# Audio-tower attention on eight cores: two steps per TensorE turn, another order of the first transfers, unread matmuls in the ramp

**Trace summary.** One profiled execution on the slowest core, in us unless ns is written; L12 is line 12 of the kernel. 1 busy time (PEld: TensorE's weight loads), 2 busy tenths in 40 slices (PEclk: granted clock), 3 DMA queues, 4 the chain that ended last, 5 costly groups with the idle time before them and its releaser, 6 DMA issues.

```text
span 338.6 us, 5695 instructions; the slowest of 8 cores (332.1 to 338.6 us)
## 1 busy us (share of the span) xinstructions
PE 304.8 (90%) x1787; PEld 233.8 (69%) x1787; DVE 216.0 (64%) x590; ACT 169.0 (50%) x478; POOL 153.6 (45%) x133
## 2 busy tenths in 40 slices
PE   1699999999999999478899999999999999999980
PEld 1588788788888887443775676777677776666770
DVE  0496999295545003388344777878788888875655
ACT  3315361403030002468339867888688877544562
POOL 1466503594993000340733484449443954444310
PEclk9999999999999999659655999999999999999996
DMA  7945014504011000001788988997899988863013
GB/s 183 235 132 200 0 29 167 194 20 176 0 47 48 3 1 2 2 0 60 220 228 242 289 242 257 298 283 242 258 277 302 275 251 252 260 189 124 1 40 84
DMA packets 44043, 51.74 MB, mean 153 GB/s; under 512 B 3959, under 2 KB 42198, under 8 KB 42894
## 3 DMA queue, kind: packets, MB, share of 16 engines
q1 hardware_dynamic: 43490, 51.12, 51.1%
q10 hardware_dynamic: 524, 0.25, 0.3%
HBM read 27.76 MB, written 18.86 MB: 138 GB/s over the span
## 4 chain that ended last, share of the span: by engine, by line
PE 29%; DMA 16%; ACT 6%; DVE 5%; issue 2%; SPq 1%; DVEq 0%; ACTq 0%
PE o_p L1200 12%; DMA scratch_scores<-raw_sb 9%; DMA bd<-scratch_scores 6%; PE e_p L1182 6%; PE s_p L1153 4%; PE o_p L1169 2%; ACT e_sb L1266 2%; PE raw_p L1135 1%; ACT parts L805 1%; PE raw_p L1219 1%; PE raw_p L1212 1%; ACT raw_sb L1252 1%; DVE y L1349 1%; DMA q_stack<-parts 1%; PE raw_p L1126 1%
## 5 line engine op out<-in xcount | busy, mean ns | idle before, releaser
L1105 POOL TENSOR_TENSOR e_sb<-e_sb,inverse 128x504 f32<-128x504 f32 x64 | 66.0, 1035 | 68.5 <-DVE inverse L1321 67.2
L385 PE MATMUL gram_p<-x_parts 128*128 128x512 f32 x336 | 83.2, 356 | 0.0
L1266 ACT ACTIVATE e_sb<-x_neg,neg_max 128x252 f32<-128x252 f32 x128 | 63.5, 499 | 29.8 <-DVE neg_max L1332 26.9
L1200 PE MATMUL o_p<-e_t,v_sb 128*32 128x128 f32 x512 | 67.5, 275 | 3.9 <-DVE y L1349 2.9
L385 PEld LDWEIGHTS gram_p<-x_parts 128*128 128x128 f32 x336 | 62.9, 188 | 11.0 <-issue 0.9
L318 POOL TENSOR_TENSOR x_raw<-x_raw,m_rows 128x3200 f32<-128x3200 f32 (+2 forms) x6 | 43.8, 7306 | 43.8 <-DMA x_raw<-in_x_rest 33.2
L1200 PEld LDWEIGHTS o_p<-e_t,v_sb 128*32 128x32 f32 x512 | 50.8, 109 | 14.8 <-issue 9.0
L1332 DVE CUSTOM_DVE_ANT_0 x_neg<-s_p,bd 128x252 f32<-128x252 f32 x128 | 48.2, 414 | 18.5 <-DMA bd<-scratch_scores 11.7
L388 PE MATMUL gram_p<-x_parts 128*128 128x512 f32 x112 | 44.3, 395 | 0.0
L1182 PE MATMUL e_p<-ident,e_sb 128*128 128x128 f32 x256 | 42.2, 288 | 0.5 <-POOL e_sb L1105 0.5
L1252 ACT ACTIVATE raw_sb<-raw_p 128x272 f32<-128x272 f32 x112 | 37.8, 387 | 9.6 <-PE raw_p L1126 9.2
(11 more groups left out here) (178 smaller groups left out, 348.6 us busy)
## 6 DMA issues: line engine op xcount, KB each, us to landing
scratch_scores<-raw_sb SPq DMA_DIRECT2D x32, 544.0 KB, 7.8
bd<-scratch_scores SPq DMA_DIRECT2D x32, 504.0 KB, 5.7
x_raw<-in_x_rest SPq DMA_DIRECT2D x4, 1600.0 KB, 8.3
q_stack<-parts SPq DMA_DIRECT2D x24, 128.0 KB, 6.6
x_raw<-in_x_rest SPq DMA_DIRECT2D x1, 1536.0 KB, 10.3
x_in<-in_x_own SPq DMA_DIRECT2D x2, 512.0 KB, 9.1
x_raw<-in_x_rest SPq DMA_DIRECT2D x1, 768.0 KB, 7.6
p_stack<-pos_parts SPq DMA_DIRECT2D x24, 32.0 KB, 1.8
```

The costliest lines, as they stand in the source:

```text
L385: nc.tensor.matmul(gram_p[bank][:, 0:2 * lags * s.D], high, data[:, t + lag:t + lag + lags, :, :].rearrange("p t a c -> p (t a c)"), start ...
L1105: nc.gpsimd.tensor_tensor(data, data, inverse[:, n % E_SLOTS, :].unsqueeze(2).to_broadcast([s.TT, 2, s.T]), ALU.mult).then_inc(normed, 1)
L1200: last = nc.tensor.matmul(o_p[rows, place:place + s.TT], v_sb[:, b, j, head // 2, cols], e_t[:, n % 2, c:c + s.TT], start=(j == 0), stop=( ...
L1266: nc.scalar.activation(e_sb[:, n % E_SLOTS, a, 0:s.T], x_neg[:, n % 2, a, :], ACT.Exp, scale=-1.0, bias=neg_max[:, n % 2, a:a + 1], accum_ ...
```

**Starting point.**

- Time, median of 3 runs: 341.03 us (340.62 to 342.34)
- Profiled execution, its own time: 340.45 us
- Its span on the slowest core: 338.6 us (cores: 332.1 to 338.6)
- TensorE busy, matmuls: 304.8 us (90%)
- VectorE busy: 216.0 us (64%)
- ScalarE busy: 169.0 us (50%)
- GpSimd busy: 153.6 us (45%)
- Transposed weights copied by VectorE (L991): 56 copies of 684 ns
- Positions added and maximum taken (L1332): 128 operations of 414 ns
- Scores stored to DRAM: 32 transfers of 544 KB, median 7.8 us to landing
- Shifted scores loaded: 32 transfers of 504 KB, median 5.7 us to landing

**Task.**

```python
def reference(x, ...):                      # x: 64 x 256 x 128, float32
    h = _L0_tok_ref(x, W, b, gamma, beta)   # 64 x 252 x 128
    h = h + _L0_attn_ref(_layernorm(h), pos_emb, Wq, bq, ...)
    h = h + _L0_ffn_ref(_layernorm(h), ...)
    return h

def _tdnn(x, W, b, gamma, beta):            # convolution over 5 frames
    y = conv_general_dilated(x, K, (1,), 'VALID', ...) + b
    mean = jnp.mean(y, axis=(0, 1))         # over all 64 sequences
    var = jnp.mean(jnp.square(y - mean), axis=(0, 1))
    y = (y - mean) * (gamma * rsqrt(var + EPS)) + beta
    return relu(y)

def _L0_attn_ref(x, ...):                   # 8 heads of 16
    q, k, v = x @ Wq + bq, x @ Wk + bk, x @ Wv + bv     # split by head
    p = pos_emb @ Wp + bp                               # 511 positions
    matrix_bd = matmul(q + pos_bias_v, p.T)
    matrix_bd = rel_shift(matrix_bd)[:, :, :, :T] * scale
    scores = matmul(q + pos_bias_u, k.T) * scale + matrix_bd
    attn = softmax(scores, axis=-1)
    return matmul(attn, v) @ Wo + bo

def _L0_ffn_ref(x_bd, ...):
    ...
    out = x                                 # adds to columns 128 and up only,
    out = out.at[..., OUTPUT_LO:OUTPUT_LO + 16].add(2.0 * oh_lo)
    ...
    return out                              # and x has columns 0 to 127
```

**Patch.** TensorE takes two steps per turn: the scores of two steps, then two transposes, then two products with the values. ScalarE and VectorE follow in pairs. `e_sb` has five slots for three. `e_t`, the transposed weights in SBUF, has four slots for two and lies in `xn_t`, which is no longer read by then. The inverse of the first sum of a pair is taken in that pair's own turn on VectorE.
SyncE issues the sixth store (`c = 5`) ahead of the loads of the second half-head, and the keys of head 1 and the queries of head 2 later.
In `project_block` TensorE gets matmuls whose results nobody reads: three of 512 columns ahead, one of 256 behind each transpose of `h` and behind the first of `xn`, and two of 512 at the end, behind the cutting of the queries.

```diff
--- before.py
+++ after.py
@@ -738,6 +738,9 @@
 
         @block.tensor
         def _(pe):
+            def keep_busy(columns):
+                nc.tensor.matmul(k_p[0][:, 0:columns], ident[:, :], y[:, 0:columns], start=True, stop=True)
+
             def turn_h(n):
                 pe.wait_ge(h_ready, n + 1)
                 if n == 0:
@@ -767,16 +770,25 @@
                 nc.tensor.matmul(bank[:, 0:NT], w_heads[:, i, :], xn_t[:, n, :], start=True, stop=True)\
                   .then_inc(projected[i], 1)
 
+            for _ in range(3):
+                keep_busy(s.NP)
             for n in range(s.PAIRS):
                 turn_h(n)
+                keep_busy(s.TP)
             for n in range(s.PAIRS):
                 turn_xn(n)
+                if n == 0:
+                    keep_busy(s.TP)
                 if n:
                     project(QUERIES, n - 1)
             project(QUERIES, s.PAIRS - 1)
 
             for n in range(s.PAIRS):
                 project(KEYS, n)
+            pe.wait_ge(high_cut[QUERIES], s.PAIRS)
+            pe.wait_ge(low_cut[QUERIES], s.PAIRS)
+            for _ in range(2):
+                nc.tensor.matmul(q_p[0][:, 0:s.NP], ident[:, :], y[:, 0:s.NP], start=True, stop=True)
 
         @block.scalar
         def _(act):
@@ -875,7 +887,8 @@
     RAW_SLOTS = 6
     RAW_BANKS = 3
     BUFFERS = 4
-    E_SLOTS = 3
+    E_SLOTS = 5
+    T_SLOTS = 4
     QUARTERS = 4
     LAST = QUARTERS - 1
     WIDE = 4 * s.TT
@@ -885,7 +898,7 @@
     RESIDUAL_BESIDE = (N - 10, N - 8, N - 6)
     LAST_ADDED = (N // 2 - 5, N // 2 - 4, N // 2 - 1, N // 2)
     MOMENTS_BESIDE = (N - 3, N - 1)
-    PROJECT_BESIDE = (N - 5, N - 3, N + 3)
+    PROJECT_BESIDE = (N - 5, N - 3)
     KEYS_OF = (PARTS, s.T - PARTS)
     OUT_ROWS = (((0, s.TT),), ((0, 112), (112, s.T - s.TT)))
     with ExitStack() as ctx:
@@ -897,7 +910,7 @@
         e_sb = sb("e_sb", [s.TT, E_SLOTS, 2, EW])
         e_sum = sb("e_sum", [s.TT, E_SLOTS, 2])
         inverse = sb("inverse", [s.TT, E_SLOTS, 2])
-        e_t = sb("e_t", [PARTS, 2, 2 * s.TP])
+        e_t = xn_t[:, 0:T_SLOTS, :]
         warm = sb("warm", [PARTS, 1])
         stats = sb("stats4", [s.TT, s.BLOCKS, 6])
         mv = sb("mv4", [s.TT, s.BLOCKS, 2])
@@ -987,8 +1000,8 @@
 
         def copy_weights(op, engine, n, done):
             engine.wait_ge(e_turned, n + 1)
-            wait(engine, o_ready, n - 1)
-            op(e_t[:, n % 2, :], e_p[n % 2][:, :]).then_inc(done, 1)
+            wait(engine, o_ready, n - T_SLOTS + 1)
+            op(e_t[:, n % T_SLOTS, :], e_p[n % 2][:, :]).then_inc(done, 1)
 
         def raw_bank(q):
             return first_p[q % len(first_p)] if q < FIRST else raw_p[jobs.index(q) % RAW_BANKS]
@@ -1059,18 +1072,23 @@
 
 
             for c in range(CHUNKS * HALVES):
-                store_raw(c)
+                if c != 5:
+                    store_raw(c)
                 half, late = divmod(c, CHUNKS)
                 if c == CHUNKS - 1:
                     load_keys(0)
                 if half >= 1 and late == 0:
+                    if half == 2:
+                        store_raw(c + 1)
                     load_bd(half - 1, 0)
                     load_bd(half - 1, 1)
+                elif half >= 1:
+                    pair, rest = divmod(half, 4)
                     if half == 1:
                         load_keys(1)
-                elif half >= 1:
-                    pair, rest = divmod(half, 4)
-                    if rest in (1, 2) and 2 * pair + rest + 1 < s.H:
+                    if half == 2:
+                        load_queries(2)
+                    if rest in (1, 2) and 2 * pair + rest + 1 < s.H and half != 1:
                         load_queries(2 * pair + rest + 1)
             load_bd(HALVES - 1, 0)
             load_bd(HALVES - 1, 1)
@@ -1198,7 +1216,7 @@
                     for j in range(2):
                         c = s.TP * j + s.TT * i
                         last = nc.tensor.matmul(o_p[rows, place:place + s.TT], v_sb[:, b, j, head // 2, cols],
-                                                e_t[:, n % 2, c:c + s.TT], start=(j == 0), stop=(j == 1))
+                                                e_t[:, n % T_SLOTS, c:c + s.TT], start=(j == 0), stop=(j == 1))
                 last.then_inc(o_ready, 1)
 
             def residual(f):
@@ -1226,20 +1244,30 @@
                     project_values(VALUES_AFTER.index(q))
             wait_copied(pe, FIRST)
             scores(0)
-            for n in range(N + 4):
-                if n + 1 < N:
-                    scores(n + 1)
-                if 2 <= n < N + 2:
+            scores(1)
+            for n in range(0, N, 2):
+                if n + 2 < N:
+                    scores(n + 2)
+                    scores(n + 3)
+                if n >= 2:
                     turn_weights(n - 2)
-                if 4 <= n < N + 4:
+                    turn_weights(n - 1)
+                if n >= 4:
                     values(n - 4)
+                    values(n - 3)
 
                 if n in RESIDUAL_BESIDE:
                     residual(RESIDUAL_BESIDE.index(n))
-                if n == N - 1:
-                    residual(LAST)
-                if n in PROJECT_BESIDE:
-                    project(PROJECT_BESIDE.index(n))
+                if n + 1 in PROJECT_BESIDE:
+                    project(PROJECT_BESIDE.index(n + 1))
+            turn_weights(N - 2)
+            values(N - 4)
+            turn_weights(N - 1)
+            values(N - 3)
+            residual(LAST)
+            values(N - 2)
+            values(N - 1)
+            project(LAST - 1)
             project(LAST)
 
         @block.scalar
@@ -1270,15 +1298,17 @@
             for q in range(FIRST):
                 if q % 3 != 1:
                     copy_raw(q)
-            for n in range(N):
-
-                for q in raw_groups(n):
-                    copy_raw(q)
-                if key_tile(n) is not None:
-                    copy_keys(key_tile(n))
-                if n - 3 >= DVE_COPIES:
-                    copy_weights(nc.scalar.copy, act, n - 3, e_copied_by_act)
-                exps(n)
+            for first in range(0, N, 2):
+                for n in (first, first + 1):
+                    for q in raw_groups(n):
+                        copy_raw(q)
+                    if key_tile(n) is not None:
+                        copy_keys(key_tile(n))
+                for n in (first, first + 1):
+                    if n - 4 >= DVE_COPIES:
+                        copy_weights(nc.scalar.copy, act, n - 4, e_copied_by_act)
+                    exps(n)
+
             def deviation(f):
                 tiles = slice(4 * f, 4 * (f + 1))
                 act.wait_ge(moments_done, f + 1)
@@ -1293,7 +1323,8 @@
                                          ACT.Identity, bias=shift[:, i:i + 1], scale=scale[:, i:i + 1])\
                       .then_inc(out_by_act, 1)
 
-            copy_weights(nc.scalar.copy, act, N - 3, e_copied_by_act)
+            for n in (N - 4, N - 3):
+                copy_weights(nc.scalar.copy, act, n, e_copied_by_act)
             nc.scalar.activation(warm[:, :], eps[:, :], ACT.Sqrt)
             for f in range(2):
                 deviation(f)
@@ -1391,23 +1422,27 @@
                     copy_raw(q)
                 if q in VALUES_AFTER:
                     copy_v(VALUES_AFTER.index(q))
-            for n in range(N + 5):
-                if n < N:
-                    add_positions(n)
-                if 1 <= n < N + 1:
+            for n in range(0, N, 2):
+                if n >= 8:
+                    copy_values(n // 2 - 4)
+                add_positions(n)
+                if n:
                     invert(n - 1)
-
-                if 6 <= n and n % 2 == 0:
-                    copy_values((n - 6) // 2)
-                if 3 <= n < DVE_COPIES + 3:
-                    copy_weights(nc.vector.tensor_copy, dve, n - 3, e_copied)
-                if n in MOMENTS_BESIDE:
-                    moments(MOMENTS_BESIDE.index(n))
-                if n == N + 1:
-                    factors(0)
-                    factors(1)
-                if n == N + 2:
-                    outputs(0)
+                add_positions(n + 1)
+                invert(n)
+                for i in (n - 4, n - 3):
+                    if 0 <= i < DVE_COPIES:
+                        copy_weights(nc.vector.tensor_copy, dve, i, e_copied)
+                if n + 1 in MOMENTS_BESIDE:
+                    moments(MOMENTS_BESIDE.index(n + 1))
+            copy_values(N // 2 - 4)
+            invert(N - 1)
+            copy_values(N // 2 - 3)
+            factors(0)
+            factors(1)
+            copy_values(N // 2 - 2)
+            outputs(0)
+            copy_values(N // 2 - 1)
             for f in range(len(MOMENTS_BESIDE), QUARTERS):
                 moments(f)
             for f in range(len(MOMENTS_BESIDE), QUARTERS):
```

**Effect.** The changed kernel takes 349.21 us (median of 4 runs, 347.41 to 349.82) against 340.82 us (median of 4). The two medians lie 8.4 us apart. The profiled execution took 349.82 us, with a span of 348.0 us on its slowest core (341.8 to 348.0 us).

The account below looks back on a forecast made before the run. The prediction took TensorE to bound the steps and the ramp's chain of waits to run through it. Pairs 4.5 us, unread matmuls 3.5 us and order 1 us sum to 9 us: 341 - 9 = 332 us, range 324 to 340 us.

Parts of the forecast that it names:

- a gain of 1 us: In the ramp, the 7.80 us store stays; the new transfer order moves the same bytes and was counted at 1 us.
- 3.5 us in the ramp: In the ramp, unread matmuls keep the clock up, most of 9.5 us halve: up to 4.5 us, counted as 3.5 us.
- 0.22 us each: In the steps, a pair saves 0.15 us at the second transpose and 0.07 us at the second product.
- 4.5 us were to arrive: In the steps, of 6.6 us over some 30 pairs, 4.5 us counted, given VectorE's waits and faster DMA needed.
- The strongest way to a loss: In the steps, VectorE waits for ScalarE each turn, 0.4 us beyond TensorE's saving; ramp's gain gone, some 353 us; slower: 0.11.

**Why the prediction was wrong.**

The forecast was 332 us, 9 us faster; the kernel became 2.16% slower, 7.4 us. The main cause is the new order of the first transfers: with the old order put back the changed kernel is only 0.84% slower than before, so the order costs about 1.3%, 4.5 us, and alone it makes the kernel before 1.13% slower. The three parts alone cost 1.13% (order), 0.64% (unread matmuls) and 0.26% (pairs, not clear of zero), together 2.03% of the 2.16% measured. That this comes out so near is partly luck: by TensorE's timelines, from the moments to its last matmul (medians of the eight cores), the parts alone cost 4.7, 2.2 and 3.1 us, 10.0 us together, and the whole change 7.5 us.

- **The order was counted as a gain of 1 us, with the remark that it moves the same bytes.** This step failed: the waits in SyncE's queue were not in the sum. SyncE issues in program order and waits in it, so a transfer put behind a wait gets that wait. The queries of head 2 went out behind the loads of the second half-head (shifted scores read back from DRAM), which wait for their stores to land, at 181.47 us instead of 173.91 us on one core; on the slowest core TensorE stood 8.3 us for them, and its clock was 0.50 from 185 to 200 us. The Trainium skill, "DMA: Bandwidth & Descriptors", section "Two DMAs through the same engine are not ordered", has the issuing engine wait on the first transfer's semaphore before it issues a dependent one; both kernels do this, and the trace shows its price for whatever stands behind in the same program. With the queries alone put back where they were, TensorE's wait fell to 1.4 us and the time from 349.2 to 345.9 us (1.24% above the kernel before instead of 2.16%), and VectorE stood 6.9 us for the second half-head's loads, for which it had not waited in the changed kernel. All of it runs while the DMA engines are at about 1.0 (1.05 to 1.07 from 185 to 200 us): what one transfer gains in this queue, another loses. What the early store, the other part of the order, costs by itself was not measured.

- **The unread matmuls were to save 3.5 us in the ramp, the stretch between the moments and the steps.** That they keep the clock up was right, and the size too: from the first raw group (unshifted scores for the relative positions) to the first scores the time fell from 14.8 to 10.6 us. Two things were not seen. The three in front, 512 columns each, start at half clock and put off the first transpose by 4 us; without them the clock was up in the raw groups all the same, and the changed kernel took 345.6 us instead of 349.2 us (1.17% above the kernel before instead of 2.16%). And what the raw groups gain doesn't last: with the unread matmuls alone, the loads of the second half-head are issued 20.2 us after the first raw group, as against 19.8 us before. The step that failed is to take the chain through TensorE before the first store for what sets the end of the ramp; in that run the queue of SyncE behind it did. With them alone the kernel is 0.64% slower.

- **The pairs were to save 0.22 us each, of which 4.5 us were to arrive.** The saving is real, and larger: 0.16 us at the transposes, 0.12 us at the products. The Trainium skill, "TensorEngine Tiling (Array Packing)", section "Key Properties", says that a change of tiling mode drains TensorE; the trace agrees, with 0.59 us for a set of transposes behind 64-row matmuls and 0.44 us for one behind 128-row matmuls. But it did not arrive: from the 13th step on the changed kernel is 0.4 us slower. The step that failed is a buffer that was not counted: a turn of two steps makes four raw groups in a row into three PSUM banks. The scores and raw groups of a turn took 1.20 us (245.75 to 246.95 us), against what is left of 4.04 us, 2 x 0.44 us, before: 0.32 us lost, and the turn went from 4.04 to 4.09 us. The turns at the end without raw groups took 3.55 us against 4.02 us; there the profile shows TensorE's wait for the output bank of the values grow from 0.9 to 2.2 us. In the first twelve steps the wait for the raw banks costs more: with the pairs alone TensorE waits 3.5 us for ScalarE's copies there, against 0.7 us. The pairs alone took 342.7 us against 341.4 us, no clear difference, though the median span of the eight cores is 2.4 us longer. These waits are read from the traces; none was taken away in a run.

- **The strongest way to a loss was named as VectorE's wait for ScalarE's exponentials in each turn of the pairs, which would give 353 us.** The wait came (11.0 us from 225 to 290 us), but in that stretch it is off the path: the chain of waits runs through TensorE and ScalarE's copies of raw groups alone. Most of the loss came from the transfers, which that sentence didn't name.

**What to carry to other kernels.**

Before moving a transfer in an in-order queue, list the waits that it will then stand behind, and compare its new time of issue with the time at which its reader gets there: the bytes say nothing about that. When steps are grouped, count every buffer that a step uses once for the whole group; a bank that was free by the next step is missing within the turn. Unread matmuls ahead of the first useful work cost their own time at half clock, here 4 us that bought nothing that could be seen; and what such matmuls win must be followed to the next transfer before it is counted.

**What was not expected of the hardware.**

With the three unread matmuls in front left out, the clock came up all the same. On one core it was 0.50 from 140 to 145 us, in which TensorE was busy for 4.83 of 5 us with ordinary work and the remaining unread matmuls, then 0.94 on average from 145 to 150 us, and 1.00 in the raw groups later. In the kernel before, TensorE was busy for all of the 10 us from 165 to 175 us, with 64-row raw groups and value projections, and the granted clock was 0.50, the level of 1.2 GHz, all the while. So a busy TensorE alone does not decide it; what in its work does, no run here shows.
